# First half tile of the context turned batch by batch, tile 0's readout added sooner, and the first query product of a group in the values' bank

## The chip, the core and the metric

The kernel is one program on one core of a Trainium2 chip. Its engines run their own instruction streams and meet at semaphores: TensorE (PE; PEld is its weight load), VectorE (DVE), ScalarE (ACT), GpSimd (POOL) and SyncE (SP), which here only issues DMAs. The metric is the time of one execution in microseconds. The kernel before took 1491.11 us, the median of three runs (1490.99 to 1491.14).

## The reference

Three stages, each added to the stream of 32 x 32 tokens with 1024 features:

```python
x = x + xattn(layernorm(x), ctx, mask)     # ctx: 32 x 257 x 1024, scores = h @ ctx.T / sqrt(1024),
                                           # masked softmax over 257 rows, readout = attn @ ctx
x = x + attn(layernorm(x), Wq, Wk, Wv, Wo) # 16 heads of 64, causal over 32 tokens, per batch
x = x + ffn(layernorm(x))                  # silu(x @ gate.T) * (x @ up.T) @ down.T, hidden 4096
```

The change touches the first two. All is computed in float32; in the second and third stage a product is made of three products of split halves (`hi`, `lo`).

## The kernel before

The 1024 tokens are eight tiles of 128 rows, and one tile holds four batches of 32 tokens. Each batch has its own context of 257 rows. 256 of them are taken as two blocks of 128 rows; the 257th, the extra row, is handled apart (`ext_columns` puts it into the turned context, `weigh_extra` on ScalarE scales the row by its probability, `add_extra` on GpSimd adds it to x).

**First stage, tile t.** The context must be turned (features on partitions) for the scores. Four steps j = 0 to 3 take 256 features each: `context(t, j)` makes 4 transposes for each of the 4 batches, into one PSUM bank per batch (banks 0 to 3, 512 columns each), and ScalarE and VectorE copy the banks out to `cT[c % 3]`, c = 4t + j. ScalarE takes the first two or three batches, VectorE the rest (`by_act`). A bank is written again when its copy of the step before is done. `scores_of(t, j)` multiplies the turned tokens `xt` with `cT` into bank 4 (`SC`). `next_turn(t)` turns the normalised tokens of tile t (in `xn[0]`) into banks 6 and 7 (`RO`), from which `next_turned` copies them to `xt`. `probabilities(t)` turns the softmax's result in bank 5 (`PT`), and `readout(t)` multiplies it with the unturned context into banks 6 and 7. `add_readout(t)` on VectorE adds the readout to x, after `add_extra(t)`; `row_stats(t)` then takes the statistics of the finished rows. Since next turn and readout share banks 6 and 7, `next_turn(t)` waits from t = 2 on for `readout_free` >= t - 1, the mark of `add_readout(t - 2)`.

The loop over t runs on every engine: while tile t's softmax and readout are made, tile t + 1's context is turned and scored. SyncE issues DMAs in the order written: pieces of tile 0 (512 KB each, half of the features of one batch), x of tile 0 behind the first of them, then tiles 1 and 2, with the extra rows of tile 0 behind tile 1. From tile 3 on it waits for a readout to free the ring of three context buffers. The mask of tile 0 and, later, of the other seven are issued by ScalarE (L721, L731). The first pieces signal `first_full[h][b]`, one by one.

At the end of the stage the finished rows are normalised and turned (`turn_rows`), and TensorE starts the query products of the second stage. `job(bank, pair, j)` makes one product of 24 matmuls. `readout(7)` uses banks 0 and 1 (`LAST_READOUT`).

**Second stage.** Four groups of four heads: four query products (`Q_BANKS`), four key products, then per tile `values` (bank 5), `scores` (banks 0 and 1), `attend` (bank 4) and `project` (banks 6 and 7). The first two query products of the next group stand at the end of a group. `pair_split` on ScalarE and `weights` on GpSimd split the weights that they need. In the last group ScalarE also normalises finished tiles for the third stage (`normalise(2, t)`), which `norm_tile` turns on TensorE.

The lines of the first stage on TensorE that the change reorders are 1084 to 1104, those of VectorE 1470 to 1496, those of ScalarE 720 to 738; the query products are at L1244 to L1250 and L1236 to L1242. The order on every engine is the order in which this code is written.

## Time and profile before

| | |
|---|---|
| median of 3 runs | 1491.11 us |
| profiled execution | 1490.79 us |
| its span, first to last instruction | 1489.0 us |
| TensorE busy | 1473.1 us (99%) |
| VectorE, ScalarE, GpSimd busy | 51%, 37%, 58% |
| context stage | up to about 141 us |
| DMA in the first three fortieths of the span | 380, 376, 382 GB/s |
| mean granted TensorE clock | 0.997 |

Busy time of TensorE counts matmuls whose ends are modelled, so it is not a measure of how well it is fed, but gaps in it are real. The idle time in brackets behind a row of the timeline is that of the engine just before the row, with what ended it. Times are microseconds from the span's start; mean durations marked ns are nanoseconds. "To landing" is the time from a DMA's issue to the arrival of its last packet.

### The profile page before, as it was taken

Reading aid. Unit: us, or ns where it says so; the run is one execution under the profiler, and the core shown is the slowest. Engines: PE = TensorE matmul, PEld = TensorE weight load, DVE = VectorE, ACT = ScalarE, POOL = GpSimd, SP = SyncE. Lnnn points to the kernel's source line nnn. Section 1 sums busy time; section 2 is a strip of 40 time slices with the busy share of each in tenths; the row PEclk is TensorE's granted clock in tenths of the full one; section 3 lists DMA queues with packets and bytes.
Section 4 is the critical chain, followed back from the end, with each engine's and each line's share of the span. In section 5 each row is a group of like instructions: output and inputs, shape, how many; then the busy total and the mean of one; then the engine's idle time right before and its main releaser. Section 6 shows DMA issues by size and latency. Waiting matters only on the chain.

```text
span 1489.0 us, 23192 instructions
## 1 busy us (share of the span) xinstructions
PE 1473.1 (99%) x7952; PEld 1198.9 (81%) x7952; DVE 766.0 (51%) x1244; ACT 550.6 (37%) x1090; POOL 869.2 (58%) x709
## 2 busy tenths in 40 slices
PE   8999999999999999999999999999999999999998
PEld 6666888888888888888888888888888888888886
DVE  4776154162361587743644635625626526436446
ACT  3456232132231354344344334344343333343342
POOL 1333211302112121679879789789788798798795
PEclk9999999999999999999999999999999999999999
DMA  9995200101101000112112121121121121121123
GB/s 380 376 382 219 70 29 29 61 24 56 56 28 57 1 1 22 50 43 78 29 55 77 35 56 56 49 63 56 49 63 49 56 63 49 42 77 33 52 63 113
DMA packets 43382, 117.35 MB, mean 79 GB/s; under 512 B 4944, under 2 KB 5200, under 8 KB 40528
## 3 DMA queue, kind: packets, MB, share of 16 engines
q1 hardware_dynamic: 42912, 116.44, 22.9%
q8 instruction: 26, 0.43, 0.1%
q10 hardware_dynamic: 432, 0.39, 0.1%
q14 instruction: 12, 0.10, 0.0%
HBM read 112.62 MB, written 4.19 MB: 78 GB/s over the span
## 4 chain that ended last, share of the span: by engine, by line
PE 92%; DVE 4%; DMA 1%; ACT 1%; issue 1%; SPq 0%; POOL 0%; DVEq 0%; ACTq 0%; POOLq 0%
PE ps L1339 38%; PE ps L1359 19%; PE ps L978 9%; PE ps L980 9%; PE ps L979 9%; PE ps L1020 3%; PE ps L1041 2%; PE ps L1066 1%; PE ps L1139 1%; PE ps L1182 1%; PE ps L984 1%; DMA cT<-in_turned 1%; DVE att L1556 1%; DVE att_z L1577 1%; DVE stats L1385 1%
## 5 line engine op out<-in xcount | busy, mean ns | idle before, releaser
L593 POOL TENSOR_TENSOR b_lo<-blk,b_hi 128x512 fp32r<-128x512 f32 x180 | 231.5, 1293 | 50.2 <-ACT b_hi L873 39.8
L504 POOL TENSOR_TENSOR w_lo<-raw,w_hi 128x2048 fp32r<-128x2048 f32 x16 | 73.6, 4599 | 274.2 <-ACT w_hi L715 274.2
L1782 DVE TENSOR_TENSOR x<-ps,x 128x1024 f32<-128x1024 f32 x195 | 224.4, 1211 | 0.0
L1339 PE MATMUL ps<-xT_hi,b_lo 128*128 128x512 f32 x480 | 186.9, 389 | 0.0
L1339 PE MATMUL ps<-xT_hi,b_hi 128*128 128x512 f32 x480 | 186.9, 389 | 0.0
L1339 PE MATMUL ps<-xT_lo,b_hi 128*128 128x512 f32 x480 | 186.9, 389 | 0.0
L1359 PE MATMUL ps<-b_hi,b_hi 128*128 128x512 f32 x420 | 166.5, 397 | 0.0
L1359 PE MATMUL ps<-b_lo,b_hi 128*128 128x512 f32 x420 | 164.0, 390 | 0.0
L1359 PE MATMUL ps<-b_hi,b_lo 128*128 128x512 f32 x420 | 163.7, 390 | 0.0
L1745 DVE TENSOR_TENSOR hid<-ps,kept 128x512 f32<-128x512 f32 x60 | 41.5, 692 | 233.7 <-PE ps L1339 193.8
L593 POOL TENSOR_TENSOR b_lo<-s_sum,b_hi 128x512 fp32r<-128x512 f32 x105 | 135.7, 1293 | 35.9 <-ACT b_hi L873 35.9
L1748 DVE TENSOR_TENSOR ps<-ps,kept 128x512 f32<-128x512 f32 x60 | 41.7, 694 | 181.7 <-PE ps L1339 152.8
L978 PE MATMUL ps<-xT_hi,w_hi 128*128 128x512 f32 x320 | 125.8, 393 | 0.9 <-DVE x L1451 0.8
L873 ACT ACTIVATE b_hi<-s_sum 128x512 fp32r<-128x512 f32 x105 | 66.2, 630 | 163.0 <-POOL s_sum L602 155.9
L980 PE MATMUL ps<-xT_hi,w_lo 128*128 128x512 f32 x320 | 124.7, 390 | 0.0
L979 PE MATMUL ps<-xT_lo,w_hi 128*128 128x512 f32 x320 | 124.7, 390 | 0.0
L873 ACT ACTIVATE b_hi<-blk 128x512 fp32r<-128x512 f32 x180 | 110.4, 622 | 24.6 <-PE ps L1339 20.4
L1339 PEld LDWEIGHTS ps<-xT_hi,b_lo 128*128 128x128 f32 x480 | 90.1, 188 | 18.7
L1339 PEld LDWEIGHTS ps<-xT_lo,b_hi 128*128 128x128 f32 x480 | 90.1, 188 | 18.7
L1339 PEld LDWEIGHTS ps<-xT_hi,b_hi 128*128 128x128 f32 x480 | 90.1, 188 | 18.6
L896 ACT ACTIVATE kept<-ps 128x512 f32<-128x512 f32 x90 | 53.7, 597 | 133.3 <-PE ps L1339 133.3
L1359 PEld LDWEIGHTS ps<-b_hi,b_hi 128*128 128x128 f32 x420 | 78.8, 188 | 24.6 <-DVE x L1782 5.6
(158 smaller groups left out, 3230.7 us busy)
## 6 DMA issues: line engine op xcount, KB each, us to landing
blk<-in_blocks SPq DMA_DIRECT2D x180, 256.0 KB, 2.7
ctx<-in_ctx SPq DMA_DIRECT2D x64, 512.0 KB, 10.7
raw<-in_w SPq DMA_DIRECT2D x19, 1024.0 KB, 4.8
x<-in_x SPq DMA_DIRECT2D x8, 512.0 KB, 5.7
ext_row<-in_ext SPq DMA_DIRECT2D x8, 512.0 KB, 14.7
out<-x SPq DMA_DIRECT2D x16, 256.0 KB, 2.6
cT<-in_turned SPq DMA_DIRECT2D x3, 1032.0 KB, 9.9
mask<-in_mask ACTq DMA_DIRECT2D x1, 224.9 KB, 6.0
```

Source lines behind the costliest of these rows:

```text
L504: pool.tensor_tensor(w_lo[wslot][:, :], raw[slot][:, :], w_hi[wslot][:, :].bitcast(F32), ALU.subtract).then_inc(split_done[slot], 1)
L593: pool.tensor_tensor(b_lo[slot][:, :], src[:, :], b_hi[slot][:, :].bitcast(F32), ALU.subtract).then_inc(block_lo, 1)
L873: act.activation(b_hi[w_slot(n)][:, :], src[:, :], ACT.Copy).then_inc(block_hi, 1)
L896: act.activation(kept[i][:, :], ps[:, Y, :], ACT.Copy).then_inc(part_kept, 1)
L978: pe.matmul(dst, stat[0], moving[0], start=start, stop=False)
L979: pe.matmul(dst, stat[0], moving[1], start=False, stop=False)
L980: return pe.matmul(dst, stat[1], moving[0], start=False, stop=stop)
L1020: mm = pe.transpose(ps[:, b, e * MB + m * P:e * MB + (m + 1) * P], ctx[t % RING][:, b, j // 2, m, at:at + P], ident[:, :])
L1339: mm = pe.matmul(ps[:, bank, :], stat[a], moving[b], start=first and m == 0, stop=(s == 3 and m == 2), skip_group_check=True)
L1359: mm = pe.matmul(ps[:, DOWN_BANKS[place] + i, :], stat[a], moving[b], start=DOWN_STARTS[place] and m == 0, stop=m == 2, skip_group_check=True)
L1748: dve.tensor_tensor(ps[:, Y + to, :], ps[:, Y + bank, :], kept[k][:, :], ALU.add)\
L1782: dve.tensor_tensor(part, ps[:, bank:bank + 2, :], part, ALU.add).then_inc(down_added, 1)
```

## The change

Four parts.

1. The first half tile (j = 0 and 1 of tile 0) is turned batch by batch: as each batch's piece lands, both steps are made, 8 transposes, into banks of `FIRST_BANKS`, so that eight banks are used and none twice. Between batches TensorE makes 10, 2 and 2 transposes of the identity into bank 4 (`FILLERS`). ScalarE copies batches 0 to 2, VectorE batch 3, and VectorE takes the statistics of x0 and normalises them first. The scores of j = 0 and 1 stand between the pieces of j = 2.
2. In the iteration of tile 0, `probabilities(0)` stands in the middle of context(1, 1). `add_readout(0)` stands ahead of the copies of context(1, 2) and of normalising x2, on GpSimd `add_extra(0)` ahead of `ext_columns(1, 2)`, on ScalarE `weigh_extra(0)` ahead of context(1, 2); context(1, 3) is copied behind the row statistics.
3. The first query product of a group is made in bank 5 and waits for the values to be kept, no longer for the last masked scores (nor, in group 0, for the last readout), which the second product waits for. Query banks are 5, 1, 4, 0.
4. In the last group ScalarE normalises tile 0 ahead of keeping the values of tile 4.

```diff
+FILLERS = (10, 2, 2, 0)
+        FIRST_BANKS = ((0, 1, 2, 3), (7, 6, 5, 4))
-        Q_BANKS = (0, 1, 4, 5)
+        Q_BANKS = (5, 1, 4, 0)
...
@@ gpsimd, loop over t
-                    if t:
-                        add_extra(t)
+                    add_extra(t)
                     ext_columns(t + 1, 2)
-                    if t == 0:
-                        add_extra(0)
...
@@ scalar
+            def first_context(b):
+                for j in range(2):
+                    act.wait_ge(c_psum, 2 * b + j + 1)
+                    act.activation(cT[j][:, b, :, 0:MB],
+                                   ps[:, FIRST_BANKS[j][b], :].rearrange("p (e m) -> p e m", e=2), ACT.Copy)\
+                        .then_inc(c_act_done, 1)
...
-            context(0, 0)
-            act.dma_start(mask[:, 0, :], mask_in[:, 0, :]).then_inc(mask_full, 16)
-            context(0, 1)
+            for b in range(3):
+                first_context(b)
+                if b == 1:
+                    act.dma_start(mask[:, 0, :], mask_in[:, 0, :]).then_inc(mask_full, 16)
...
-                context(t + 1, 1)
-                probabilities(t)
                 if t:
-                    weigh_extra(t)
+                    context(t + 1, 1)
+                    probabilities(t)
+                else:
+                    context(1, 1, range(0, 2))
+                    probabilities(0)
+                    context(1, 1, range(2, 4))
+                weigh_extra(t)
                 context(t + 1, 2)
-                if t == 0:
-                    weigh_extra(0)
...
+                    if last and st == 3:
+                        normalise(2, 0)
                     if st + 1 < NT:
                         keep_values(st + 1)
...
@@ tensor
+                elif t == 0:
+                    pe.wait_ge(c_act_done, 4)
                 turn(xn[0], next_bank(t)).then_inc(next_psum, 1)
...
+            def first_context():
+                for b in range(BT):
+                    pe.wait_ge(first_full[0][b], 16)
+                    for j in range(2):
+                        for e in range(2):
+                            at = (2 * j + e) * P
+                            for m in range(MT):
+                                mm = pe.transpose(ps[:, FIRST_BANKS[j][b], e * MB + m * P:e * MB + (m + 1) * P],
+                                                  ctx[0][:, b, 0, m, at:at + P], ident[:, :])
+                        mm.then_inc(c_psum, 1)
+                    for i in range(FILLERS[b]):
+                        pe.transpose(ps[:, SC, 0:P], ident[:, :], ident[:, :])
...
-            context(0, 0)
-            context(0, 1)
+            first_context()
             next_turn(0)
-            context(0, 2)
+            context(0, 2, range(0, 2))
             scores_of(0, 0)
+            context(0, 2, range(2, 3))
             scores_of(0, 1)
+            context(0, 2, range(3, 4))
             context(0, 3)
...
-                pe.wait_ge(att_read, (g + 1) * 8)
                 if last:
+                    pe.wait_ge(att_read, (g + 1) * 8)
...
-                    job(0, 0, 0).then_inc(q_done, 1)
+                    pe.wait_ge(v_kept, (g + 1) * 8)
+                    job(Q_BANKS[0], 0, 0).then_inc(q_done, 1)
                     attend(NT - 1)
                     project(NT - 2)
-                    job(1, 0, 1).then_inc(q_done, 1)
+                    pe.wait_ge(att_read, (g + 1) * 8)
+                    job(Q_BANKS[1], 0, 1).then_inc(q_done, 1)
...
             pe.wait_ge(xt_ready, 4)
-            pe.wait_ge(readout_free, NT)
             job(Q_BANKS[0], 0, 0).then_inc(q_done, 1)
             turn_rows(6)
             turn_rows(7)
+            pe.wait_ge(readout_free, NT)
             job(Q_BANKS[1], 0, 1).then_inc(q_done, 1)
...
@@ vector
-            context(0, 0)
             next_stats(0)
             next_normalise(0)
-            context(0, 1)
+            first_context(3)
             next_turned(0)
...
-                context(t + 1, 2)
-                if t + 2 < NT:
-                    next_stats(t + 2)
-                    if t == 0:
-                        context(1, 3)
-                    next_normalise(t + 2)
-                add_readout(t)
+                if t:
+                    context(t + 1, 2)
+                    if t + 2 < NT:
+                        next_stats(t + 2)
+                        next_normalise(t + 2)
+                    add_readout(t)
+                else:
+                    next_stats(2)
+                    add_readout(0)
+                    context(1, 2)
+                    next_normalise(2)
                 row_stats(t)
-                if t:
-                    context(t + 1, 3)
+                context(t + 1, 3)
```

VectorE in the iteration of tile 0, from the last copies of tile 1's context(1,1) on; before (COPY cT is a context copy, xn the normalised tokens of tile 2, L1451 the readout):

```order
26 L1414 COPY cT<-ps 128x2x256 [waits c_psum] x3
29 L1392 BN_AGGR mean_var_next<-stats_next 128x2 [waits dve_first]
30 L1394 TENSOR_SCALAR var_next<-mean_var_next 128x1 [waits dve_first]
31 L1414 COPY cT<-ps 128x2x256 [waits c_psum]
32 L1401 TENSOR_SCALAR xn<-x,mean_var_next,rstd_next 128x1024 [waits next_psum,next_scale_ready]
33 L1451 SCALAR_TENSOR_TENSOR x<-ps,inv_valid,x 128x512 [waits ext_added,inv_ready,readout_done]
34 L1451 SCALAR_TENSOR_TENSOR x<-ps,inv_valid,x 128x512
35 L1385 BN_STATS stats<-x 128x6 [waits readout_free]
```

And in the changed kernel, where the readout is L1496:

```order
25 L1459 COPY cT<-ps 128x2x256 [waits c_psum]
29 L1432 TENSOR_SCALAR var_next<-mean_var_next 128x1 [waits dve_first]
30 L1496 SCALAR_TENSOR_TENSOR x<-ps,inv_valid,x 128x512 [waits ext_added,inv_ready,readout_done]
31 L1496 SCALAR_TENSOR_TENSOR x<-ps,inv_valid,x 128x512
32 L1459 COPY cT<-ps 128x2x256 [waits c_psum] x2
33 L1439 TENSOR_SCALAR xn<-x,mean_var_next,rstd_next 128x1024 [waits next_psum,next_scale_ready]
34 L1423 BN_STATS stats<-x 128x6 [waits readout_free]
37 L1507 TENSOR_SCALAR mean_var<-mean_var 128x1 [waits dve_first]
38 L1459 COPY cT<-ps 128x2x256 [waits c_psum]
```

The two copies of context(1,2) now stand behind the readout and its wait for `ext_added`, and the copy of context(1,3) behind the row statistics.

TensorE at the end of the context stage, before (L1066 is `readout(7)`, L984 a turn of rows, L978 the first matmul of the query product):

```order
355 L1066 MATMUL ps<-ctx,pT 32x512 [waits xt_ready,pt_ready]
356 L1066 MATMUL ps<-ctx,pT 32x512 x15
357 L984 MATMUL ps<-ident,xn 128x128 [waits xt_ready,xn_ready]
358 L984 MATMUL ps<-ident,xn 128x128 x7
359 L978 MATMUL ps<-xT_hi,w_hi 128x512 [waits readout_free,xt_ready,split_done0]
```

And changed, from the turn behind the readout to the second query product:

```order
350 L1097 MATMUL ps<-ctx,pT 32x512 [waits xt_ready,pt_ready]
352 L1000 MATMUL ps<-ident,xn 128x128 [waits xt_ready,xn_ready]
353 L1000 MATMUL ps<-ident,xn 128x128 x7
354 L994 MATMUL ps<-xT_hi,w_hi 128x512 [waits xt_ready,split_done0]
380 L1000 MATMUL ps<-ident,xn 128x128 [waits xt_ready,xn_ready]
381 L1000 MATMUL ps<-ident,xn 128x128 x7
382 L994 MATMUL ps<-xT_hi,w_hi 128x512 [waits readout_free]
```

The wait for `readout_free` moved from the first query product to the second.

## Rows read from the trace of the kernel before

**Rows 1.** Waits of TensorE, whole run: line, releaser, total, times, longest.

```profile
PE ps L984 <- ACT xn L770: 0.7, 1, 0.7
```

**Rows 2.** Timeline of TensorE, opening: start, duration in us, idle before.

```profile
10.04 4.53 PE L1020 MATMUL ps<-ident,ctx 128*128 128x128 f32 x20 [0.16 <-DMA ctx<-in_ctx]
...
29.04 3.64 PE L1066 MATMUL ps<-ctx,pT 128*32 128x512 f32 x32 [0.65 <-ACT pT L689]
```

**Rows 3.** Stretches: length, busy us of engines, granted clock, DMA share, GB/s.

```profile
8.20:8.40 0.20, 0.00 (x0) 0.00 (x0) 0.00 (x0) 0.20 (x1) 0.00 (x0) 0.50 0.90 369
...
15.10:15.20 0.10, 0.07 (x1) 0.07 (x2) 0.10 (x1) 0.00 (x0) 0.00 (x0) 1.00 1.43 573
...
26.00:32.00 6.00, 5.35 (x50) 3.08 (x52) 1.92 (x5) 2.98 (x8) 0.20 (x1) 1.00 1.02 404
...
83.00:84.00 1.00, 1.00 (x24) 0.44 (x17) 0.91 (x2) 0.00 (x0) 0.06 (x1) 1.00 0.00 0
```

**Rows 4.** DMA of the extra rows of tile 0, then of the masks.

```profile
L380 SPq DMA_DIRECT2D ext_row<-in_ext x1: 1092/1092/1092, 13.0 to 13.0; - x1
DMA to landing us min/median/max: 16.4/16.4/16.4
...
L731 ACTq DMA_DIRECT2D mask<-in_mask x1: 335/335/335, 26.0 to 26.0; - x1
DMA to landing us min/median/max: 6.0/6.0/6.0
```

**Rows 5.** Timeline, iteration of tile 0 and start of tile 1's.

```profile
34.27 1.15 ACT L695 ACTIVATE ext_row<-ext_row,prob_ext 128x1024 f32<-128x1024 f32 x1
...
35.50 2.51 POOL L531 TENSOR_TENSOR x<-x,ext_row 128x512 f32<-128x512 f32 x2 [1.98 <-ACT ext_row L695]
...
38.38 0.69 DVE L1414 COPY cT<-ps 128x512 f32<-128x512 f32 x1 [1.29 <-PE ps L1020]
...
38.99 0.80 DVE L1401 TENSOR_SCALAR xn<-x,mean_var_next,rstd_next 128x1024 f32<-128x1024 f32 x1
...
39.71 1.40 DVE L1451 SCALAR_TENSOR_TENSOR x<-ps,inv_valid,x 128x512 f32<-128x512 f32 x2
...
41.26 1.06 PE L984 MATMUL ps<-ident,xn 128*128 128x128 f32 x8 [1.01 <-DVE x L1451]
...
42.71 0.15 DVE L1462 TENSOR_SCALAR mean_var<-mean_var 128x1 f32<-128x1 f32 x1
...
48.65 0.64 PE L1066 MATMUL ps<-ctx,pT 128*32 128x512 f32 x4
```

**Rows 6.** Chain that ended last, a steady tile: start, us, what.

```profile
57.84 1.02 PE ps L984 x8
...
64.32 3.57 PE ps L1066 x32
```

**Rows 7.** Timeline, end of the context stage.

```profile
139.35 1.23 DVE L1467 TENSOR_TENSOR xT_lo<-ps,xT_hi 128x1024 fp32r<-128x1024 f32 x1 [2.12 <-ACT xT_hi L710]
...
140.77 1.09 PE L984 MATMUL ps<-ident,xn 128*128 128x128 f32 x8
...
142.69 0.47 PE L978 MATMUL ps<-xT_hi,w_hi 128*128 128x512 f32 x1 [0.83 <-DVE x L1451]
```

**Rows 8.** Timeline, end of the first group.

```profile
234.20 4.59 POOL L504 TENSOR_TENSOR w_lo<-raw,w_hi 128x2048 fp32r<-128x2048 f32 x1 [39.30 <-ACT w_hi L715]
...
236.56 0.29 DVE L1561 TENSOR_REDUCE att_neg<-att 128x4 f32<-128x128 f32 x1
...
238.84 0.50 PE L978 MATMUL ps<-xT_hi,w_hi 128*128 128x512 f32 x1
```

**Rows 9.** Timeline, last group.

```profile
522.80 1.23 ACT L770 ACTIVATE xn<-x,shift,rstd 128x1024 f32<-128x1024 f32 x1
...
524.31 1.04 PE L984 MATMUL ps<-ident,xn 128*128 128x128 f32 x8
...
545.44 0.19 PEld L978 LDWEIGHTS ps<-xT_hi,w_hi 128*128 128x128 f32 x1 [0.51 <-DVE att L1556]
```

More of the change, by code:

```diff
@@ L671, in next_turned, with context @@
                 act.activation(flat(xt[:, 0:4, :]), ps[:, next_bank(t), :], ACT.Copy).then_inc(next_act_done, 1)
-            def context(t, j):
+            def first_context(b):
[4 more added lines that the diff above has]
+                        .then_inc(c_act_done, 1)
+            def context(t, j, batches=range(BT)):
                 c = t * KP + j
@@ L676, in context @@
                     return
-                for b in range(by_act(c)):
+                for b in batches:
+                    if b >= by_act(c):
+                        continue
                     act.wait_ge(c_psum, turned_before(c) * BT + b + 1)
@@ L824, in group @@
                         keep_heads(NT - 1)
-                    if last and st >= 3 and st != NT - 1:
+                    if last and st > 3 and st != NT - 1:
                         normalise(2, st - 3)
@@ L994, in next_turn, with context @@
                     pe.wait_ge(readout_free, t - 1)
+                elif t == 0:
+                    pe.wait_ge(c_act_done, 4)
                 turn(xn[0], next_bank(t)).then_inc(next_psum, 1)
-            def context(t, j):
+            def first_context():
[10 more added lines that the diff above has]
+                        pe.transpose(ps[:, SC, 0:P], ident[:, :], ident[:, :])
+            def context(t, j, batches=range(BT)):
                 c = t * KP + j
@@ L1004, in context @@
                 before = max((i for i in range(c) if by_pe(i)), default=None)
-                for b in range(BT):
+                for b in batches:
                     if t == 0 and j % 2 == 0:
@@ L1026, in scores_of @@
                 if by_pe(c):
[L1027 to L1028 removed]
+                    pe.wait_ge(c_act_done, act_before(max(c + 1, 2)))
+                    pe.wait_ge(c_dve_done, dve_before(max(c + 1, 2)))
                     pe.wait_ge(ext_column, turned_before(c + 1))
@@ L1096, in _ @@
                 context(t + 1, 0)
-                context(t + 1, 1)
-                probabilities(t)
                 if t:
+                    context(t + 1, 1)
+                    probabilities(t)
                     context(t + 1, 2)
+                else:
+                    context(1, 1, range(0, 2))
+                    probabilities(0)
+                    context(1, 1, range(2, 4))
                 readout(t)
@@ L1406, in next_turned, with first_context @@
                 dve.tensor_copy(flat(xt[:, 4:8, :]), ps[:, next_bank(t) + 1, :]).then_inc(next_dve_done, 1)
+            def first_context(b):
+                for j in range(2):
+                    dve.wait_ge(c_psum, 2 * b + j + 1)
+                    dve.tensor_copy(cT[j][:, b, :, 0:MB],
+                                    ps[:, FIRST_BANKS[j][b], :].rearrange("p (e m) -> p e m", e=2))\
+                        .then_inc(c_dve_done, 1)
             def context(t, j):
```

3 lines of the change are left out of this document (1 added, 2 removed).

## Prediction

> **What bounds the kernel now.** I read the page first: TensorE is busy for 99% of the span, so only time in which TensorE waits can be won, and the change adds no matrix work beyond 14 small fillers. Next the list of waits of TensorE, of which the change can touch three: the next turn of tile 2 on `add_readout` (1.01 us, L984) [rows 5], the first query product on the same line (0.83 us, L978) [rows 7], and a turn on ScalarE's normalised rows (0.7 us) [rows 1]. The opening is bound by DMA: the first transposes come as their pieces land, and the last 20 of the first half tile run in 4.53 us at the low clock [rows 2]. Then I read the timeline around tile 0's readout [rows 5], and at the end of the context stage [rows 7], since what decides is which wait ends last there, not how long the one in front is.
>
> **First half tile by batch.** Before, columns j=1 of a batch wait for banks 0 to 3 to be copied out, and VectorE copies a batch before it takes the statistics of x0. Now each piece is turned whole (8 transposes) as it lands, in its own two banks. The fourth piece began at 10.04 [rows 2]; 8 transposes at the full clock take 1.02 us [rows 6]. So the half tile is turned at about 11.1 and the rows of x0, whose chain on VectorE now starts at its landing, wait for nothing. After that the second half's pieces arrive one per 1.28 us (512 KB at the 404 GB/s of rows 3 is 1.30), and tile 1's first half a little later: I get the readout of tile 0 at about 25.6 where it began at 29.04 after a 0.65 us wait for pT [rows 2]. That is 3.4 us, but it isn't the gain, since what follows is held by something else.
>
> The fillers keep TensorE busy where it idled; the granted clock was 0.50, the 1.2 GHz level, at 8.2 and back at 1.00 by 15.1 [rows 3], and it fell after TensorE had waited for two pieces in a row. If it falls none the less and stays low as before, the opening loses about 1.7 us of these 3.4; by the next paragraph TensorE then still stands at VectorE's copy at about the same time. I cost the fillers at nothing for that reason.
>
> **Tile 0's readout, added sooner.** New order on VectorE: statistics of x2, `add_readout(0)`, the two copies of context(1,2), normalising x2, the row statistics, the copy of context(1,3). `add_readout(0)` waits for GpSimd's `add_extra(0)`, which waits for ScalarE's `weigh_extra(0)`, which waits for ext_row of tile 0. That row is issued at 13.0 and lands 16.4 us later [rows 4], at 29.4. Before, nobody noticed: ScalarE came to it at 34.27 [rows 5]. Now it is what ends last. Worked forward with the durations of rows 5: 29.42 + 1.15 (ScalarE) = 30.57, start 0.08 later, + 2.51 (GpSimd) = 33.16, start 0.14 later, `add_readout` at 33.3. x2 is issued right behind ext_row 0 and its statistics end before that (one more transfer and 1.7 us: 32.4 to 32.7). Then 1.40 + 0.04, so that the two copies of context(1,2), now queued behind the readout, begin at 34.72; a copy passes the engine on after 0.61 (38.38 to 38.99), two after 1.22, normalising x2 after 0.72 (38.99 to 39.71); the row statistics run from 41.15, right behind 39.71 + 1.40, through the instruction of 42.71, 1.63 until the next begins: the copy of context(1,3) begins at 38.29 and ends at 38.98 (0.69). TensorE, which has turned context(1,2) by 31.0, waits for these copies at context(1,3) from 33.8 to 35.4 and before its last scores from about 37.5 to 39.05, some 3 us in all.
>
> The last scores of tile 1 then start at 39.05 and the next turn 0.96 later, at 40.0, where it stood at 41.26 after 1.01 us of waiting [rows 5]: 1.26 gained. Before, the copy of 38.38 ended at 39.07, so the scores start when they did; what is won is the wait behind them. From the next turn to the readout of tile 1 it took 41.26 to 48.65, that is 7.39; in a steady tile 57.84 to 64.32, that is 6.48 [rows 6]. The difference, 0.91, is the softmax of tile 1 standing behind readout, row statistics and fill on VectorE; now VectorE is free at 39.6, before the scores end, and it goes too. Together 2.17.
>
> A term against it: ScalarE issues the other seven tiles' masks behind exps(0), at 26.03 before [rows 4], at about 24.3 now. It landed 6.0 us after its issue, while ext_row took 16.4 [rows 4], so it doesn't queue behind SyncE's transfers but is served among them. All of it can now fall ahead of ext_row 0 and x2. At 404 GB/s [rows 3] its 225 KB are 0.56 us; part of it was ahead before as well. I take 0.3 (bounds 0 and 0.56). The Trainium skill, "DMA: Bandwidth & Descriptors", section on queues, rings and completion order, says that a DMA engine goes round the queue rows that have work, a packet at a time; the 6.0 against 16.4 us agree. By that rule the mask is shared in as I assume; if the two queues were served in the order of issue, this term would be zero and the sum 0.3 us better.
>
> Does it last to the end of the stage? The transfers of tiles 5 to 7 are issued when a readout ends, so they move with it, and the queue had run dry before tile 6's (nothing moved from 83 to 84 [rows 3]). So what waits for those transfers moves too. First term: 2.17 - 0.3 = 1.9 us (bounds 1.2 to 2.3).
>
> **First query product in bank 5.** It no longer waits for `add_readout(7)`, only for the split weights and the first four row tiles, ready at 140.6 (subtraction at 139.35, 1.23 long [rows 7]). The turn before it starts at 140.77 and passes the engine on some 0.95 later (its 1.09 include the last one's tail), so 141.7 in place of 142.69: 0.96. The wait on the readout stands 7 us later, when it has long ended. Row tiles 6 and 7 are turned 1 us sooner; if row 7 isn't normalised by then, part of this goes. Bounds 0.5 to 1.0.
>
> **Between the groups** the product goes to bank 5 and waits for v instead of the masked scores. It started at 238.84, and the masked scores had been read at 236.56; what it waited for was GpSimd's split of the weights, 234.20 + 4.59 = 238.79 [rows 8]. That wait stays, three times. Zero (bounds -0.1 to 0.1).
>
> **Last group: normalising tile 0 ahead of keeping v.** It saves the 0.36 + 0.36 us in front of it, and TensorE goes on 0.53 us sooner. But the next normalised tile is ready at 522.80 + 1.23 = 524.03 and was used at 524.31, so TensorE waits there and keeps 0.2; and at 545.44 it stands again on VectorE, whose own chain of masks doesn't move [rows 9]. Zero in the end (bounds -0.1 and 0.5).
>
> **Sum** against the profiled execution's own 1490.79 us (span 1489.0 and 1.8 around it): 1490.79 - 1.9 - 0.95 = 1487.95. The median of the runs is 0.3 above that execution: 1488.3.
>
> **The rivals.**
> - *ext_row doesn't hold it.* If the row is usable sooner than its landing says, TensorE runs through: readout 0 ends at 29.1, the scores of tile 1 at 36.7, and the next turn is 4.6 sooner. With 0.91 and 0.96 the time is 1484.7. Against it: the context pieces started TensorE at the very landing (10.04).
> - *The clock falls in the two new stalls.* TensorE then idles for some 3 of 5.3 us. Before, the clock went down at 8.2 [rows 3] when TensorE had waited for piece after piece, and some 6.8 us passed until it was up by 15.1. If that happens here behind 37.5 or 39, the turns and scores up to tile 1's readout run at half speed, and 6.8 us at the low level are 3.4 us of work lost: 1488.3 + 3.4 = 1491.7, slower than before. It decides only if the clock stays low for more than 5.7 us; a shorter fall gives 1489 to 1491. For the forecast speaks that the engine does more here than it did then, and that a 1.0 us wait at 40.2 didn't touch it. The Trainium skill, "TensorE: Matmul & The Clock Gate", Part 1, tells of just these two levels, 1.2 and 2.4 GHz; the 4.53 us for 20 transposes, 0.23 each, at the low one [rows 2], against 1.02 for 8, 0.13 each, in a steady tile [rows 6], agree roughly.
> - *It doesn't do what it says.* The chain from ext_row comes 1.3 us later than I think and the next turn stays at 41.3; only the query product counts: 1491.11 - 0.96 = 1490.15.
> - *The last group keeps its 0.5.* 1487.8.
>
> **How the numbers follow.** Forecast 0.60, with a range of its own of 1487.6 to 1489.1; ext_row no bound 0.06; clock 0.14; nothing from the readout 0.11; last group 0.09. The 80% range takes in the forecast, the last group and most of the clock case and of the third: 1487.3 to 1490.4. About 0.2%, or 3.0 us, is what a measurement of this kernel tells from no change, so the line is at 1488.1, inside the forecast. Faster by over 0.2%: 0.06 + 0.09 + 0.25 of the 0.60, so 0.40. Slower by over 0.2% (above 1494.1) needs a fall of the clock twice or more: 0.03. Same: 0.57.
>
> **What would show it.** In the new profile: ScalarE's `weigh_extra(0)` starting at the landing of ext_row, 29.4 to 29.9, with its idle time put down to DMA; GpSimd's add right behind; two waits of TensorE on VectorE's copies, 1.5 us each, at 34 to 39; the next turn at 40.0 to 40.4; readout of tile 1 at 46.5 to 46.9; no wait on L1451 at the query product. The granted clock should be 1.00 from 4.9 on. The prediction is wrong if readout 1 starts outside 45.5 to 47.5, if the gain at 48 us isn't still there at 130.

## The result, and the profile after

The changed kernel takes 1488.55 us (median of 18 executions, 1487.56 to 1489.19), the kernel before 1491.38 on the same chip (18 executions, 1490.99 to 1491.83): ratio 0.9981, 95% interval 0.9974 to 0.9988. The forecast was 1488.3 us with a range of 1487.3 to 1490.4. The profiled execution took 1488.17 us with a span of 1486.4, against 1490.79 and 1489.0 before: 2.62 us less, where the sum said 2.85.

Five groups of rows from the changed kernel show where. First the timeline from the issue of tile 0's extra rows to the readout of tile 1 (start, duration, engine, line, operation; in brackets the idle time before it and its cause). They answer to [rows 4, 5].

```profile
10.81 1.04 PE L1000 MATMUL ps<-ident,xn 128*128 128x128 f32 x8
12.81 1.12 SPq L385 DMA_DIRECT2D ext_row<-in_ext  x1
22.82 2.84 PE L1051 MATMUL ps<-ident,ctx 128*128 128x128 f32 x24 [1.14 <-DMA ctx<-in_ctx]
26.87 3.64 PE L1097 MATMUL ps<-ctx,pT 128*32 128x512 f32 x32
29.63 1.15 ACT L706 ACTIVATE ext_row<-ext_row,prob_ext 128x1024 f32<-128x1024 f32 x1 [2.33 <-DMA ext_row<-in_ext]
30.86 2.50 POOL L536 TENSOR_TENSOR x<-x,ext_row 128x512 f32<-128x512 f32 x2 [5.38 <-ACT ext_row L706]
33.51 1.41 DVE L1496 SCALAR_TENSOR_TENSOR x<-ps,inv_valid,x 128x512 f32<-128x512 f32 x2 [0.70 <-POOL x L536]
34.84 1.28 DVE L1459 COPY cT<-ps 128x512 f32<-128x512 f32 x2
35.58 1.25 PE L1051 MATMUL ps<-ident,ctx 128*128 128x128 f32 x8 [0.27 <-DVE cT L1459]
40.17 1.09 PE L1000 MATMUL ps<-ident,xn 128*128 128x128 f32 x8
46.65 1.92 PE L1097 MATMUL ps<-ctx,pT 128*32 128x512 f32 x16
```

The chain is the one forecast. ScalarE stands at `weigh_extra(0)` until the extra rows land (2.33 us of idle time put down to the DMA, where it came at 34.27 before and waited for nothing), GpSimd adds for 2.50, VectorE adds the readout at 33.51, and its copies of context(1,2) follow. The next turn stands at 40.17 without a wait on `add_readout` (41.26 before), the readout of tile 1 at 46.65 (48.65 before). The chain that ended last says it in its own form (start, duration, what):

```profile
12.81 16.74 DMA ext_row<-in_ext
29.58 0.05 issue
29.63 1.16 ACT ext_row L706
...
30.86 2.51 POOL x L536 x2
...
33.51 0.15 DVE x L1496
```

By this chain the kernel's end hangs on one transfer between 12.81 and 29.58, and what TensorE gains in those 17 us is lost again. The runs below bear it out. The granted clock of two stretches, answering to [rows 3]:

```profile
5.00:6.00 1.00, 1.00 (x6) 1.00 1.04 426
...
8.00:9.00 1.00, 1.00 (x10) 1.00 1.05 430
```

Columns are stretch, length, busy TensorE (instructions), granted clock, DMA share and GB/s. At 8.2 the clock had been 0.50, the 1.2 GHz level; now it is 1.00, the 2.4 GHz level, in each microsecond from 5 to 15 and in the stretches from 26 to 58, the two waits at 35 to 39 among them. Before, TensorE had stood at two pieces in a row when it fell; now it is busy in each microsecond from 5 to 12. In the opening this column alone doesn't tell the rate (the section on the opening shows it), so durations stand beside it: the eight transposes at 10.81 take 1.04 us and those at 40.17, behind the two waits, 1.09, which is the full rate.

The query product, answering to [rows 7]:

```profile
138.87 1.09 PE L1000 MATMUL ps<-ident,xn 128*128 128x128 f32 x8
139.71 0.48 PE L994 MATMUL ps<-xT_hi,w_hi 128*128 128x512 f32 x1
```

It starts 0.84 behind the turn and waits for nothing; before, 142.69. That is 2.98 sooner, about the most that the change ever gains. The end of a group, answering to [rows 8]:

```profile
231.21 4.59 POOL L509 TENSOR_TENSOR w_lo<-raw,w_hi 128x2048 fp32r<-128x2048 f32 x1 [39.31 <-ACT w_hi L726]
235.93 0.19 PEld L994 LDWEIGHTS ps<-xT_hi,w_hi 128*128 128x128 f32 x1 [0.51 <-issue]
235.94 0.49 PE L994 MATMUL ps<-xT_hi,w_hi 128*128 128x512 f32 x1
```

GpSimd's split ends at 231.21 + 4.59 = 235.80, 2.99 sooner than before, but the product follows 0.14 later, where 0.05 passed before (238.79 to 238.84), and TensorE's idle time is no longer put down to GpSimd but to "issue". That is a loss of 0.09. ScalarE's last copies of a query product (`qT`), at the same place in each group, stand 2.99, 2.90, 2.82 and 2.70 sooner than before in groups 0 to 3: some 0.1 goes at each of the three group ends, 0.3 in all, and with 2.6 the change arrives.

### The profile page after: what moved, and what is told of

Read it like the earlier page. It is cut to its first block, busy times and chain, and to the rows that moved or that the text cites. A ratio compares the mean times of both kernels' runs of the same rounds, so it can differ in the third digit from the quotient of the medians.

```text
span 1486.4 us, 23221 instructions
## 1 busy us (share of the span) xinstructions
PE 1473.6 (99%) x7966; PEld 1198.0 (81%) x7966; DVE 766.2 (52%) x1244; ACT 550.7 (37%) x1090; POOL 869.1 (58%) x709
## 4 chain that ended last, share of the span: by engine, by line
PE 91%; DVE 4%; DMA 2%; SPq 1%; issue 1%; ACT 1%; POOL 0%; DVEq 0%; ACTq 0%
PE ps L1377 38%; PE ps L1397 19%; PE ps L994 9%; PE ps L996 9%; PE ps L995 9%; PE ps L1051 2%; PE ps L1097 1%; PE ps L1072 1%; DMA ext_row<-in_ext 1%; PE ps L1175 1%; PE ps L1218 1%; PE ps L1000 1%; SPq L368 1%; DMA cT<-in_turned 1%; DVE att L1603 1%
## 5 line engine op out<-in xcount | busy, mean ns | idle before, releaser
L1397 PEld LDWEIGHTS ps<-b_hi,b_hi 128*128 128x128 f32 x420 | 78.8, 188 | 24.5 <-DVE x L1829 5.5
```

Of the source, the lines that this page charges most:

```text
L1397: mm = pe.matmul(ps[:, DOWN_BANKS[place] + i, :], stat[a], moving[b], start=DOWN_STARTS[place] and m == 0, stop=m == 2, skip_group_check=True)
```

## The experiments

Twelve runs, in three sets, each set with its own executions of the kernel before (1491.10, 1490.91 and 1490.91 us). Medians of different sets are compared by their distance from that. The changed kernel's is -2.83.

| kernel | us | lowest to highest | against before | ratio, 95% |
|---|---|---|---|---|
| only the query product (part 3) | 1489.94 | 1489.67 to 1490.82 | -1.16 | 0.9983 to 1.0002 |
| only the first half tile (part 1) | 1489.44 | 1488.92 to 1490.05 | -1.66 | 0.998 to 0.9999 |
| only the readout sooner (part 2) | 1489.37 | 1488.44 to 1489.65 | -1.73 | 0.9979 to 0.9998 |
| changed without part 2 | 1488.72 | 1488.4 to 1489.26 | -2.38 | 0.9975 to 0.9994 |
| changed, extra rows sooner | 1487.00 | 1486.71 to 1487.25 | -3.91 | 0.9963 to 0.9984 |
| before, extra rows sooner | 1490.94 | 1490.54 to 1491.35 | +0.03 | 0.999 to 1.001 |
| changed without fillers | 1488.48 | 1487.7 to 1489.07 | -2.43 | 0.9974 to 0.9993 |
| changed, group end's waits swapped | 1488.17 | 1487.52 to 1488.96 | -2.74 | 0.9971 to 0.999 |
| both edits | 1486.51 | 1486.1 to 1486.88 | -4.40 | 0.996 to 0.9982 |
| both, 16 transposes ahead | 1486.74 | 1486.28 to 1486.86 | -4.17 | 0.996 to 0.9982 |
| both, without fillers | 1486.45 | 1486.13 to 1486.87 | -4.46 | 0.9959 to 0.9981 |
| changed without part 4 | 1488.09 | 1487.72 to 1489.03 | -2.82 | 0.9972 to 0.9991 |

The interval of the first row takes in 1: by its times alone that part can't be told from no change.

### Which part brings what

The theory: the query product is a gain of its own, and parts 1 and 2 are two ways to the same one, since both end in the chain from the extra rows to the next turn; together they bring little more than either alone.

Part 3 alone, put into the kernel before (with the waits of the group ends as in the change):

```diff
-        Q_BANKS = (0, 1, 4, 5)
+        Q_BANKS = (5, 1, 4, 0)
...
-            pe.wait_ge(readout_free, NT)
             job(Q_BANKS[0], 0, 0).then_inc(q_done, 1)
             turn_rows(6)
             turn_rows(7)
+            pe.wait_ge(readout_free, NT)
             job(Q_BANKS[1], 0, 1).then_inc(q_done, 1)
```

> The kernel before with part 3 alone (query banks 5, 1, 4, 0 and the moved waits). Theory: the readout of tile 1 stays at 48.65, the first query product starts at 141.7 (0.96 sooner than 142.69), and each of the three group ends gives 0.1 back, since a second semaphore wait stands behind the one on GpSimd's split: at the end of the last group 0.7 are left, time 0.6 to 0.7 below the kernel before. Rival: the group ends cost nothing and the 0.3 us went elsewhere: the query product's 0.96 is still there at 550 us.

The opening of this execution was 0.6 later than that of the kernel before, so places are compared by their distance. Its query product starts 93.16 us behind the readout of tile 1 (142.41 - 49.25), before it was 94.04 (142.69 - 48.65): 0.88 gained at the place. The query copies also fall back by 0.07 to 0.09 at each group end, so the loss there belongs to part 3. The median fell by 1.16, more than the 0.6 that the group ends leave of the 0.88; the profile can't say why, and the scatter of 1.15 us between its executions covers it.

Part 1 alone, the kernel before with the first half tile turned batch by batch, fillers included (TensorE's side; ScalarE and VectorE copy as in the changed kernel):

```diff
-            context(0, 0)
-            context(0, 1)
+            first_context()
             next_turn(0)
```

> The kernel before with part 1 alone (first half tile by batch). Theory: the gain at tile 1 is pinned by what hangs on the extra row's landing at 29.6, so that part 1 alone, with the old order behind it, gives nearly as much as parts 1 and 2 together: next turn of tile 2 at 39.4, held by the late readout add, and readout of tile 1 at 46.8 against 46.65 in the changed kernel; time 1.9 below before. Rival: the readout added sooner is what earns the 2.0 us; then this run keeps at most 0.5 of them (readout of tile 1 at 48 or later).

Part 2 alone, the kernel before with the readout of tile 0 added sooner (GpSimd's side; the order of TensorE, ScalarE and VectorE in this iteration is the changed kernel's):

```diff
-                    if t:
-                        add_extra(t)
+                    add_extra(t)
                     ext_columns(t + 1, 2)
-                    if t == 0:
-                        add_extra(0)
```

> The kernel before with part 2 alone (tile 0's readout added sooner). Theory: weigh_extra starts at the extra row's landing, 29.4 to 29.6, as in the changed kernel, and the same chain sets the end of tile 1's scores: next turn of tile 2 at 40.1, readout of tile 1 at 46.6, 2.0 us won without the first half tile by batch. Rival: without the earlier turning of tile 0 TensorE itself is late, and readout of tile 1 starts at 47.5 or later.

Either alone brings the readout of tile 1 to almost the same place: 46.98 with part 1 alone, 47.17 with part 2 alone, 46.65 with both, against 48.65. With the medians, 1.66 and 1.73. They don't add up. The timeline with part 1 alone tells how a faster opening helps without part 2:

```profile
32.60 1.15 ACT L709 ACTIVATE ext_row<-ext_row,prob_ext 128x1024 f32<-128x1024 f32 x1
...
38.04 1.40 DVE L1489 SCALAR_TENSOR_TENSOR x<-ps,inv_valid,x 128x512 f32<-128x512 f32 x2
39.59 1.06 PE L999 MATMUL ps<-ident,xn 128*128 128x128 f32 x8 [1.01 <-DVE x L1489]
```

The wait of 1.01 on `add_readout` is still there, as in [rows 5], but everything in front of it came 1.67 sooner. With part 2 alone the opening is as late as before (the first turn at 15.70 where the changed kernel has 10.81), and the chain is held where the changed kernel's is:

```profile
30.16 1.15 ACT L706 ACTIVATE ext_row<-ext_row,prob_ext 128x1024 f32<-128x1024 f32 x1 [0.60 <-DMA ext_row<-in_ext]
...
34.03 1.41 DVE L1488 SCALAR_TENSOR_TENSOR x<-ps,inv_valid,x 128x512 f32<-128x512 f32 x2 [0.64 <-POOL x L536]
39.68 1.07 PE L1067 MATMUL ps<-cT,xt 128*32 128x257 f32 x16 [0.25 <-issue]
```

The next turn and the readout of tile 1 came later than was expected of this run (40.69 and 47.17, not 40.1 and 46.6), as much later as the extra rows: from the start of `weigh_extra(0)` to the next turn it is 10.53 us here, 10.54 in the changed kernel.

The same from the other side, the changed kernel with part 2 undone (again GpSimd's side of it):

```diff
-                    add_extra(t)
+                    if t:
+                        add_extra(t)
                     ext_columns(t + 1, 2)
+                    if t == 0:
+                        add_extra(0)
```

> The changed kernel with the old order in tile 0's iteration (part 2 undone). Theory: readout of tile 1 at 46.8, so 0.1 to 0.2 us slower than the changed kernel, no difference that can be timed. Rival (part 2 earns the gain): 1.5 to 2 us slower.

The next turn waits 1.01 on `add_readout` again, at 39.87, the readout of tile 1 is at 47.27, and the median is 0.45 closer to the kernel before's. At the readout of tile 1 part 2 brings 0.33 (46.98 to 46.65) or 0.62 (47.27 to 46.65) on top of part 1. So it is worth some 0.3 to 0.6 there, and 1.7 without part 1.

### What holds the chain

If it is the landing of the extra rows, they need only be asked for sooner. Tile 0's extra rows and tile 2's x are issued ahead of the second half of tile 1 (DMAs only; the same edit was made to the kernel before):

```diff
-            tile(1)
-            extra_rows(0)
-            tile(2)
+            sync.dma_start(x[:, 1, :], x_in[:, 1, :]).then_inc(x_full[1], 16)
+            for b in range(BT):
+                context(1, 0, b).then_inc(ctx_full[1][0], 16)
+            extra_rows(0)
+            sync.dma_start(x[:, 2, :], x_in[:, 2, :]).then_inc(x_full[2], 16)
+            ...
             extra_rows(1)
```

> The changed kernel with the extra row of tile 0 and x of tile 2 issued ahead of the second half of tile 1's context instead of behind it. Theory: the landing of the extra row is what holds tile 1; now it lands by 25, add_readout(0) starts at 31.2 in place of 33.5 and ends the chain no more, the next turn of tile 2 stands at 38.3 and the readout of tile 1 at 44.8 (46.65), 1.8 us faster than the changed kernel; TensorE waits some 0.3 us for tile 1's second half at 30.8. Rival: the chain is as late without the landing (GpSimd's add or VectorE's order holds it), or the second half that lands two transfers later costs as much: under 0.5 us.

> The kernel before with the same two DMAs moved forward. Theory: nobody waited for the extra row there, so nothing moves: next turn of tile 2 at 41.3, readout of tile 1 at 48.65, time as before within 0.3 us. Rival: DMA order is worth something by itself (over 0.5 us either way).

In the changed kernel it takes another 1.1 us away (-3.91 against -2.83), in the kernel before nothing. All its executions (to 1487.25) lie below all those of the two other variants of the changed kernel in this set (from 1487.52). The timeline of the changed kernel with it:

```profile
23.64 2.84 PE L1058 MATMUL ps<-ident,ctx 128*128 128x128 f32 x24 [0.18 <-DMA ctx<-in_ctx]
27.98 1.19 ACT L713 ACTIVATE ext_row<-ext_row,prob_ext 128x1024 f32<-128x1024 f32 x1
29.25 2.51 POOL L543 TENSOR_TENSOR x<-x,ext_row 128x512 f32<-128x512 f32 x2 [2.94 <-ACT ext_row L713]
31.91 1.41 DVE L1503 SCALAR_TENSOR_TENSOR x<-ps,inv_valid,x 128x512 f32<-128x512 f32 x2 [1.79 <-POOL x L543]
31.93 1.97 PE L1058 MATMUL ps<-ident,ctx 128*128 128x128 f32 x16 [0.59 <-DMA ctx<-in_ctx]
39.50 1.09 PE L1007 MATMUL ps<-ident,xn 128*128 128x128 f32 x8
```

ScalarE no longer waits for a DMA, and both waits of TensorE on VectorE's copies are gone. GpSimd's add is still late (1.79 of VectorE's time) but hidden. This settles it: the landing was the bound in the changed kernel, and wasn't in the kernel before, where the row had landed 5 us before anyone asked. The edit moves x of tile 2 as well, but in the changed kernel its statistics had ended at 32.8, before GpSimd's add (33.4), so it is the row that held. Five profiles say the same without this edit: in every kernel that adds tile 0's readout sooner and has the row in its old place, the next turn stands 10.53 to 10.55 us behind the start of `weigh_extra(0)`, while the readout of tile 0 starts anywhere from 26.27 to 29.12.

What holds TensorE next is another transfer of the same queue, the second half of tile 1's context, which the edit has put behind the row. TensorE waits 0.59 for it at 31.93, and the chain that ended last runs through it:

```profile
14.58 17.30 DMA ctx<-in_ctx
```

In the four variants of the changed kernel with this edit the next turn stands 7.57 or 7.58 us behind the end of that wait. The gain at the readout of tile 1 was less than forecast (45.98 in place of 44.8). Of the 1.2 missing, some 0.8 is this execution's own: in the kernel with both edits, further below, whose first piece landed 0.5 sooner, the readout is at 45.18.

### Why the opening is late in some executions

The first rows on TensorE, of the changed kernel:

```profile
1.62 2.82 PE L1115 MATMUL ps<-ident 128*128 128x128 f32 x12 [1.62 <-POOL ident L481]
4.71 1.76 PE L1022 MATMUL ps<-ident,ctx 128*128 128x128 f32 x8 [0.26 <-DMA ctx<-in_ctx]
6.31 1.25 PE L1026 MATMUL ps<-ident 128*128 128x128 f32 x10
```

and of the one with the extra rows sooner, where this part of the code is the same:

```profile
1.63 2.82 PE L1122 MATMUL ps<-ident 128*128 128x128 f32 x12 [1.63 <-POOL ident L488]
5.31 1.97 PE L1029 MATMUL ps<-ident,ctx 128*128 128x128 f32 x8 [0.86 <-DMA ctx<-in_ctx]
7.08 2.34 PE L1033 MATMUL ps<-ident 128*128 128x128 f32 x10
...
12.89 1.04 PE L1007 MATMUL ps<-ident,xn 128*128 128x128 f32 x8
```

The first piece landed 0.6 later, and that became 2.1 at the first turn, since TensorE kept the lower rate for longer: the ten fillers took 2.34 in place of 1.25, 0.23 each and not 0.13, and the second piece's eight transposes behind them 1.66 in place of 1.04. The fillers stood in the way themselves: the second piece was taken up at 9.21, though in the run with 16 transposes below, where the first piece was as late (5.29), the second was there at 7.92.

Little of the 2.1 goes further. TensorE's next wait is the one for tile 1's first half, 1.14 us in the changed kernel, which goes on at 22.82; here it is 0.18, and TensorE goes on at 23.64. The 0.8 between them is about what the transfers themselves are later. The run with the waits swapped (below), whose first turn stands at 12.68, goes on at 23.51 after 0.26.

Whether the fillers do any good at all is asked of the changed kernel without them:

```diff
-FILLERS = (10, 2, 2, 0)
+FILLERS = (0, 0, 0, 0)
```

> The changed kernel without the 14 filler transposes. Theory: the granted clock falls at about 8.2 and the readout of tile 0 starts 1 to 1.7 us later (28 to 28.6), but the next turn of tile 2 still stands at 40.2, held by the extra row; time as the changed kernel's within 0.3 us. Rival: the clock's fall is paid in full, 1.5 us slower. Third: the clock doesn't fall without them.

```profile
7.39 4.60 PE L1022 MATMUL ps<-ident,ctx 128*128 128x128 f32 x24 [0.64 <-DMA ctx<-in_ctx]
```

The granted clock reads 1.00 at 8 to 9 and at 15 to 16 also without them, and the time is the same within the scatter (1488.48; -2.43 against -2.83). So it isn't the fillers that keep this column from the fall to 0.50 that the kernel before shows. But the column doesn't tell the rate here: 24 transposes took 4.60, 0.19 each, so TensorE was at the lower rate until about 11 (an estimate from their spacing, 0.22 in early rows and 0.11 in late ones), and the first turn stands at 11.83, 1.0 later than with fillers. In the other kernel without them, at the end, the second piece's eight took 1.09, the full rate. Whether fillers bring the full rate sooner thus stays open. The time doesn't show it, since the next turn hangs on the extra rows here too (30.08 to 40.63). What else of part 1 keeps the column up, I take to be the eight transposes per piece in place of four, with no wait on banks between them; no run shows that apart.

The last set took up the other side, the idle time ahead of the first piece: 16 transposes of the identity there in place of 12, on top of both edits (the second follows below).

```diff
-WARM = 12
+WARM = 16
```

> The kernel of both edits with 16 transposes of the identity ahead of the first context piece, where it has 12. In the profiles so far the first piece of the context landed either at about 4.7 us or at 5.2 to 5.4, and TensorE stood idle before it for 0.3 or 0.8 to 1.3. Behind the short gap ten fillers took 1.25 us, behind the long one 2.34 (at half the rate), and the first turn came at 10.8 or at 12.7 to 12.9. Theory: it is the idle before the first piece that keeps the rate down. Four more transposes at 0.235 each (2.82 for 12) end at 5.4, no gap is left, and the first turn comes at 11.1 to 11.6 whenever the piece lands; the times of the executions lie closer together and the median falls by 0 to 0.7, to 1486.1 to 1486.8. Rival: the rate doesn't hang on that gap, and the first turn stays at 12.5 or later in a profile where the piece landed late; then the time is the other kernel's or up to 0.5 longer.

Two of these figures are off: the long wait was 0.80 to 1.00 us in the profiles so far, and behind a short one of 0.37 the ten fillers took 1.78 in one of them.

```profile
1.62 3.32 PE L1122 MATMUL ps<-ident 128*128 128x128 f32 x16 [1.62 <-POOL ident L488]
5.29 1.09 PE L1029 MATMUL ps<-ident,ctx 128*128 128x128 f32 x8 [0.35 <-DMA ctx<-in_ctx]
6.22 1.25 PE L1033 MATMUL ps<-ident 128*128 128x128 f32 x10
7.92 1.09 PE L1029 MATMUL ps<-ident,ctx 128*128 128x128 f32 x8 [0.44 <-DMA ctx<-in_ctx]
11.41 1.04 PE L1007 MATMUL ps<-ident,xn 128*128 128x128 f32 x8
```

Here the piece landed late (5.29), and still the first eight transposes took 1.09 where they took 1.97, and the first turn is at 11.41, as the theory said. The last four of the 16 took 0.50 together, so they ran at the full rate already. But the median didn't fall (1486.74 against 1486.51, 7 executions each, overlapping), and the profile says why: TensorE now stands 1.23 us for tile 1's first half and goes on at 23.50, where the run with the rows sooner goes on at 23.64. Of 1.48 us won at the first turn (12.89 to 11.41) 0.13 are left at the next turn (39.50 to 39.37).

Nor is it shown that the idle time ahead of the first piece keeps the rate down. One profile agrees. Two profiles with the old opening, part 2 alone and part 3 alone, had the same idle time and went different ways, the first at the full rate, the second at the lower one:

```profile
5.42 0.66 PE L1046 MATMUL ps<-ident,ctx 128*128 128x128 f32 x4 [0.97 <-DMA ctx<-in_ctx]
5.45 1.11 PE L1047 MATMUL ps<-ident,ctx 128*128 128x128 f32 x4 [1.00 <-DMA ctx<-in_ctx]
```

What sets the moment of the change of rate stays open.

### The group ends

Swapping the two waits of TensorE at a group's end, so that the one which ends last stands last:

```diff
-                    pe.wait_ge(split_done[0], g + 2)
                     pe.wait_ge(v_kept, (g + 1) * 8)
+                    pe.wait_ge(split_done[0], g + 2)
                     job(Q_BANKS[0], 0, 0).then_inc(q_done, 1)
```

> The changed kernel with the two waits in front of a group's first query product in the other order: first for the kept values, then for GpSimd's split. Theory: the 0.09 to 0.12 us that each of the three group ends lost are the second wait's own passing, behind the one that ends last; with the late one last they come back, the first product starts 0.05 after the split's end, and 0.3 us are won. Rival: the loss is from the bank or its copy; no change at the group ends.

```profile
232.54 4.59 POOL L509 TENSOR_TENSOR w_lo<-raw,w_hi 128x2048 fp32r<-128x2048 f32 x1 [39.30 <-ACT w_hi L726]
237.18 0.19 PEld L994 LDWEIGHTS ps<-xT_hi,w_hi 128*128 128x128 f32 x1 [0.43 <-POOL w_lo L509]
237.19 0.50 PE L994 MATMUL ps<-xT_hi,w_hi 128*128 128x512 f32 x1
```

The product starts 0.06 behind the split's end (237.13), as before the change, and the idle time is put down to GpSimd again with the 0.43 of [rows 8]. From one group's last query copy to the next group's it is 100.81, 100.78 and 100.82 us in the changed kernel, 100.72, 100.73 and 100.73 with the waits swapped, and 100.72, 100.70 and 100.70 in the kernel before. All the kernels together say it more surely: in the six with the second wait behind the late one the 18 such distances are 100.77 to 100.82, in the eight others the 24 are 100.70 to 100.76. So nearly all of the loss was the second wait, over long since, but standing behind the late one. In time, 0.25 us can't be told from the scatter of this pair of runs (1488.17, -2.74 against -2.83).

### Both edits, and what is left over

> The changed kernel with both edits that the last runs pointed to: tile 0's extra rows and tile 2's x ahead of tile 1's second half in SP's queue, and at a group's end the wait on the kept values ahead of the wait on the split weights. If the two gains add, as they must if the first sits in the opening (-1.5 in the runs so far) and the second at the three group ends (3 x 0.05 to 0.08 = 0.15 to 0.25), it takes 1486.8 us (1486.5 to 1487.1), and group ends are 100.73 us apart. The rival, that the second wait costs nothing and the scatter of the opening made the difference: 1487.0, group ends 100.8 apart.

1486.51 us (the profiled execution has a span of 1484.4): 4.40 less than the kernel before, 1.57 more of a gain than the changed kernel's. The readout of tile 1 is at 45.18, the query product at 138.22, group ends are 100.71, 100.70 and 100.73 apart. It beats both kernels.

The same without the 14 fillers:

> The kernel of both edits without its 14 filler transposes of the identity between the first batches of the context. In the changed kernel taking them out moved nothing (1488.48 against 1488.55), but there the landing of tile 0's extra rows held what follows; here it doesn't. Theory: the granted clock stays at 1.00 without them, as it did in that run, and the time is that of the kernel with them, 1486.8 (+-0.3). Rival: they keep the clock up; without them the clock falls to 0.50 in the opening as in the kernel before, the first turn comes at 15 instead of 11 to 13, and some 1.5 to 2 of it reach the end: 1488.3 to 1488.8.

1486.45: the fillers can go. The pieces' transposes ran at the full rate without them (1.09 for eight from the second piece on), and the first turn stands at 10.87.

And part 4 undone in the changed kernel:

```diff
-                    if last and st == 3:
-                        normalise(2, 0)
...
-                    if last and st > 3 and st != NT - 1:
+                    if last and st >= 3 and st != NT - 1:
```

> The changed kernel with the normalisation of the last group's first norm tile left on ScalarE where the kernel before has it (part 4 undone). The prediction gave this part 0: what the earlier norm gains at its own turn is lost at the next wait on VectorE's masked scores. So the same time as the changed kernel, 1488.5 (1488.2 to 1488.8), and the last group's checkpoints within 0.05 of it; the rival, that the part is worth the 0.2 us that its turn gained, gives 1488.7, and the waits on ScalarE's xn in the last group 0.2 longer in sum.

The distance from before is the same, 2.82. One list of waits for each kernel, of TensorE in the last group (for whom, us in total, times, longest); without part 4:

```profile
PE ps L998 <- ACT xn L784: 0.7, 1, 0.7
```

and with it:

```profile
PE ps L994 <- DVE att L1603: 0.2, 1, 0.2
PE ps L1000 <- ACT xn L784: 0.2, 1, 0.2
```

This execution is 0.12 later as a whole at the last query copy. From there on the first norm turn comes 0.53 sooner with part 4 (513.11 against 513.76), the second 0.23 (521.38, 521.73), but where ScalarE takes up the third stage's norm behind the group (542.38, 542.51) the two stand alike: 76.41 and 76.42 us behind the last query copy. Part 4 is worth nothing, as forecast; 1488.09 itself lies 0.1 below the interval that was named, and this set's kernel before ran 0.5 below that of the result.

## Why the prediction was right, and where it was not

**Right: what ends last.** The forecast put the chain extra rows, ScalarE, GpSimd, VectorE, copies in place of the wait that was removed, with `weigh_extra(0)` at 29.4 to 29.9 (29.63), `add_readout` at 33.3 (33.51), the next turn at 40.0 to 40.4 (40.17), the readout of tile 1 at 46.5 to 46.9 (46.65). The run with the rows sooner shows that it was this transfer. The part of the gain from the softmax no longer standing behind the readout was 0.91; next turn to readout is 6.48 in place of 7.39, to the hundredth. First term: 1.9 forecast, 2.0 measured.

**Right: the query product.** 0.95 forecast, 0.98 between the readout of tile 1 (-2.00) and the query product (-2.98); 0.88 in the run that had this part alone. At the place itself it is 1.08, since the turn passes the engine on after 0.84 and not 0.95; the turn in front of it is 1.90 sooner, so 0.10 of the first term had gone on the way.

**Right: the last group, zero**, by the run without part 4; the rival that it keeps its 0.5 (1487.8) falls with it.

**Wrong: the group ends.** "That wait stays, three times. Zero (bounds -0.1 to 0.1)." Each costs 0.1, at the bound, and three make 0.3: the first two terms came out 0.13 larger than forecast, the group ends took 0.29 and a last 0.07 went behind them, so that 2.85 became 2.62 in the profiled execution. Errors of both signs offset each other here, so the closeness of the sum is partly luck. I had read the diff as one wait in place of another. It was one wait that had ended early before another that hadn't, with the order turned round: before, the masked scores were waited for first. The bound was per place and should have been multiplied by three in the sum.

**Wrong in the middle, without effect: the opening.** The readout of tile 0 came at 26.87, not 25.6, because TensorE stood 1.14 us for tile 1's first half. So the two waits on VectorE's copies, 1.5 each in the forecast, were 0.27 and 1.33 (the profile puts the second down to "issue", but the copy of context(1,3) ends at 39.06 and the scores start at 39.16): TensorE came to them later. The end didn't move, since the chain from the extra rows sets it. The sum was safe against this error just because its term was read from the wait that ends last.

**The rivals.** "ext_row doesn't hold it" (1484.7) falls by ScalarE's 2.33 us at the DMA. "The clock falls in the two new stalls" (1491.7): the granted clock was 1.00 in them, and the eight transposes behind the second took 1.09, the full rate. The sign "1.00 from 4.9 on" came true in the column only: the transposes show the lower rate until about 6 (8 in 1.76 at 4.71). "It doesn't do what it says" (1490.15): the next turn did move, by 1.09. The share of 0.3 for the masks of the other tiles stays open: from the first piece to the landing of the row it is 24.5 to 25.3 us in four profiles whose transfers are issued alike, a scatter larger than the term.

The median of the runs was to be 0.3 above the profiled execution and is 0.38 above it. With the 0.23 that the sum missed these are the 0.3 between 1488.25 and 1488.55.

## What to carry to other kernels

When a wait is taken away, work out by the clock which transfer or engine is asked next, and when it was issued: here two changes, either worth 1.7 us alone, gave 2.0 together, since together they ran into one 512 KB transfer, and moving that transfer in its queue gave more than the second of them. Where an engine waits for two things, put the wait that ends last in the last place; a wait long over, behind it, costs 0.1 us each time it is passed. And follow what is won in the opening up to the next wait for a transfer before you count it: 1.48 us won at the first turn were 0.13 some 28 us later, since TensorE then stood longer for tile 1's first half.

## What the runs showed that was not expected

- A semaphore wait that is satisfied still costs about 0.09 us on TensorE where it stands behind the one that ends last: the first matmul is 0.14 behind the releaser in place of 0.05 or 0.06, and the idle time is then named "issue".
- TensorE ran 128x128 transposes at 0.235 us each (12 in 2.82) while the granted clock in the windows was 1.00, in every kernel, and at 0.13 later. The granted clock alone doesn't tell the rate in the first microseconds; the duration of like instructions does. By estimates from the spacing of the transposes (0.22 and 0.11 us) the rate changed between about 6 and 7.6 us in the five profiles with fillers and 0.26 to 0.46 us of idle time ahead of the first piece, at 10 to 10.5 in the two with 0.80 and 0.86, and, without fillers, at about 5.6 behind 0.28 and about 11 behind 0.33. In the run with 16 transposes it came before the first piece. No run shows what decides it.
- A DMA issued behind others on SyncE's queue landed 16.7 us after its issue (512 KB, at some 405 GB/s over all), though 512 KB at that rate are 1.3 us. By estimate 16.7 us are some 13 transfers of this size: 18 were issued ahead of it, about 8 of them had been moved (331 GB/s over the first 12.8 us), so ten stood before it, and the rest is its own and what moved beside it. The earlier place in the queue brought it in before anyone asked.
- With that transfer out of the way, the next one in the queue sets the time: in four kernels the next turn stands 7.57 or 7.58 us behind the wait for tile 1's second half, though their first turns stand anywhere from 10.87 to 12.89.
